# Unread TensorE products in waits of a decoder layer's front and end

**Profile.** How to read it: one execution, slowest core, us unless ns; L and a number is a source line. 1 busy time by engine, 2 the same in 40 slices (tenths; PEclk the granted TensorE clock), 3 DMA queues, 4 the chain that set the end, 5 groups by cost and what they waited for, 6 DMA issues and landing times.

```text
span 223.4 us, 4678 instructions; the slowest of 8 cores (221.1 to 223.6 us)
## 1 busy us (share of the span) xinstructions
PE 177.7 (80%) x1693; PEld 151.8 (68%) x1693; DVE 182.3 (82%) x398; ACT 99.4 (44%) x195; POOL 108.3 (48%) x124
## 2 busy tenths in 40 slices
PE   0296388669979999899999999999999888830812
PEld 0175275456868998799878899999889767620501
DVE  6797998799999979989986677736896798789581
ACT  2485482301175947468426425435423344531310
POOL 4229746839969788198531713650133223260000
PEclk9999855999999999999999999999999999995555
DMA  4993656886834356832530002001000000000001
GB/s 131 249 283 126 168 175 159 197 214 132 240 93 140 98 149 163 233 78 76 120 84 1 3 2 69 1 4 37 3 0 4 0 1 4 0 20 18 0 0 37
DMA packets 24168, 19.62 MB, mean 88 GB/s; under 512 B 16422, under 2 KB 20366, under 8 KB 24146
## 3 DMA queue, kind: packets, MB, share of 16 engines
q1 hardware_dynamic: 23602, 17.89, 30.0%
q0 software_dynamic: 544, 1.44, 2.6%
HBM read 14.30 MB, written 4.51 MB: 84 GB/s over the span
## 4 chain that ended last, share of the span: by engine, by line
PE 39%; DVE 23%; POOL 12%; issue 11%; SPq 5%; DMA 5%; ACT 2%; DVEq 0%; POOLq 0%; ACTq 0%
PE slot L590 11%; PE slot L666 8%; DVE rope L1345 5%; PE slot L648 4%; POOL split L425 3%; DMA sincosT<-in_sinT 3%; PE slot L638 2%; SPq L570 2%; POOL ffn_rows L1072 2%; POOL rope_sums L1103 2%; POOL ffn_rows L1025 2%; PE slot L828 2%; PE slot L614 2%; DVE split L425 2%; PE slot L677 2%
## 5 line engine op out<-in xcount | busy, mean ns | idle before, releaser
L590 PE MATMUL slot<-xT_hi,wqk_hi 128*128 128x200 f16 x80 | 22.9, 286 | 9.1 <-DVE rope L1345 4.6
L666 PE MATMUL slot<-V,probs 101*100 101x68 f32 x256 | 24.9, 250 | 0.0
L666 PEld LDWEIGHTS slot<-V,probs 101*100 101x100 f32 x256 | 24.2, 168 | 0.5 <-issue 0.2
L1345 DVE SCALAR_TENSOR_TENSOR rope<-slot,bqk_scaled,sincosT 128x400 f32<-128x400 f32 x40 | 23.0, 623 | 1.3 <-PE slot L590 1.1
L590 PE MATMUL slot<-xT_lo,wqk_hi 128*128 128x200 f16 x80 | 22.8, 286 | 0.0
L590 PE MATMUL slot<-xT_hi,wqk_lo 128*128 128x200 f16 x80 | 22.8, 285 | 0.0
L1102 POOL TENSOR_TENSOR rope_sums<-rope 128x200 f32<-128x200 f32 x20 | 14.8, 741 | 12.6 <-DVE rope L1345 9.0
L957 ACT ACTIVATE split<-rope_sums 128x400 f16<-128x400 f32 x20 | 10.7, 536 | 17.6 <-POOL rope_sums L1103 15.0
L1072 POOL TENSOR_TENSOR ffn_rows<-ffn_rows 128x512 f32<-128x512 f32 (+2 forms) x8 | 11.6, 1453 | 14.3 <-DVE ffn_rows L1182 14.3
L974 ACT ACTIVATE probs<-slot 101x800 f32<-101x800 f32 x16 | 13.4, 838 | 11.5 <-PE slot L644 11.5
L1089 POOL TENSOR_TENSOR rstd<-var_eps,half 100x1 f32<-100x1 f32 (+1 forms) x10 | 6.9, 686 | 23.8 <-DVE var_eps L1288 23.8
(11 more groups left out here) (242 smaller groups left out, 553.0 us busy)
## 6 DMA issues: line engine op xcount, KB each, us to landing
rotated_qk<-split SPq DMA_DIRECT2D x20, 200.0 KB, 2.8
QA<-rotated_qk SPq DMA_DIRECT2D x32, 100.0 KB, 2.8
XK<-in_woT SPq DMA_DIRECT2D x8, 256.0 KB, 4.8
QA<-in_wqkT SPq DMA_DIRECT2D x6, 256.0 KB, 6.4
XK<-in_wqkT SPq DMA_DIRECT2D x4, 256.0 KB, 8.3
KA<-rotated_qk SPq DMA_DIRECT2D x8, 100.0 KB, 3.1
ffn_rows<-in_w_down SPq DMA_DIRECT2D x2, 352.0 KB, 3.4
XK<-in_wvT SPq DMA_DIRECT2D x2, 256.0 KB, 8.3
```

The costliest lines, as they stand in the source:

```text
L590: ins = pe.matmul(out, a(x), b(y), start=(first and i == 0), stop=(last and i == len(pairs) - 1))
L666: ins = pe.matmul(tile(at, *t)[0:T, n // 4, (n % 4) * W:(n % 4) * W + W], PR[kind][j % 2][0:keys, n * T:(n + 1) * T], v, start=True, stop= ...
L1345: ins = dve.scalar_tensor_tensor(out=rot[:, k, :, h, :], in0=ps[:, 0, h * N:(h + 1) * N].unsqueeze(1).broadcast_to([P, 2, N]), scalar=bqs[ ...
```

**Timings so far.**

| what | value |
|---|---|
| time, median of 3 runs | 228.47 us (227.72 to 234.59) |
| profiled execution, its own time | 226.32 us |
| span of its slowest core (core 3) | 223.6 us; the other cores 221.1 to 223.4 |
| mean granted TensorE clock of the cores | 0.918 to 0.936; core 3: 0.918 |
| busy, PE / DVE / ACT / POOL | 177.7 / 182.3 / 99.4 / 108.3 us |
| chain that ended last, by engine | PE 39%, DVE 23%, POOL 12%, issue 11% |

**Computes.**

```python
def reference(x, ctx_512, ...):
    x = x + attn(layernorm(x))            # qkv + bias, rotate q and k, softmax with a sink, out projection
    x = x + xattn(layernorm(x), ctx_512)  # 16 heads of 16, causal, no bias
    x = x + ffn(layernorm(x))
    return x

def ffn(x, w_gate, w_up, w_down, up_idx, down_idx):
    qx, sx, sc = reorder_quantize(x, up_idx)          # row maximum -> scale, round to fp8
    g, u = qlinear(qx, w_gate), qlinear(qx, w_up)     # 256 -> 704
    t = silu(g) * u
    qt, st, sct = reorder_quantize(t, down_idx)
    return qlinear(qt, w_down)                        # 704 -> 256
```

**Modification.** Ahead of ten units of TensorE's list it issues extra matmuls into the unit's own slot, after the wait for that slot and before the unit's other waits and products; nobody reads what they write, as the unit's first product starts its accumulation anew. For the units at the end each is a product of 400 columns (`idb`, `maskM`, bf16), for those of group 0 one of 200 columns (`xT`, fp16). The numbers are 6 to 8 for `qk` 2 to 7 and for `v` 0 of group 0, and in group 1, 36 for `tT` 0, 2 for `qT` 1 and 24 for `tT` 1.

```diff
+WARM = {(1, ("tT", 0)): 36, (1, ("tT", 1)): 24, (1, ("qT", 1)): 2, (0, ("qk", 2)): 6, (0, ("qk", 3)): 6, (0, ("qk", 4)): 8, (0, ("qk", 5)): 8, (0, ("qk", 6)): 8, (0, ("qk", 7)): 8, (0, ("v", 0)): 8}
+
@@ -696,6 +698,14 @@
             def part(at, g, i, unit):
                 what = unit[0]
+                if at in WARM:
+                    wait(pe, claim(at, *unit))
+                    early = g == 0 and what in ("qk", "v")
+                    for _ in range(WARM[at]):
+                        if early:
+                            pe.matmul(tile(at, *unit)[:, 0, 0:N], xT[1][0][:, 0, 0:P], xT[1][0][:, 0, :], start=True, stop=True)
+                        else:
+                            pe.matmul(tile(at, *unit)[0:T, 0, 0:4 * T], idb[0:T, 0:T], maskM[:], start=True, stop=True)
                 if what in ("xT", "qk", "v", "ctxT", "xq", "xk", "xv", "qT", "G", "U", "tT", "D"):
                     ps, done = tile(at, *unit), full_sem(at, *unit)
```

**Predicted.** It took TensorE, where the change acts, to wait mostly for VectorE and lose its clock in those waits. 2.0 us from the end and 0.6 from the front made 2.6 us: 225.9 us, range 223.6 to 228.8.

**After the run.** The kernel now needs 0.67% less time.

The changed kernel takes 226.55 us (median of 20 runs, 225.27 to 228.13), the kernel before 228.22 us in the same comparison: ratio 0.9933, 95% interval 0.9908 to 0.9958, or 1.5 us less (0.67% of 228.2). The profiled execution took 225.86 us; its slowest core (core 3) has a span of 224.0 us, the others 219.9 to 223.9. The mean granted clock of the cores was 0.918 to 0.936 before and is 0.973 to 0.992 now.

What follows compares the result with a forecast made beforehand.

Steps and rivals of the forecast that it cites:

- 2.0 from the end: End: gate and up products, last down products and turns together save 2.0 us, all on the path, if the clock holds.
- 0.6 from the front: Front: projection on the chain speeds up if the clock stays up; counted as 0.6 us after limits from VectorE and later stages.
- fit into TensorE's waits of 8.0 and 4.5 us: End: at full clock 36 products take 6 us and 24 take 4 us, within the waits for the late turns.
- the gate and up products fall from 2.57 to 1.6 us: End: if the clock holds, gate and up products on the chain fall from 2.57 to about 1.6 us.
- the last down products from 1.67 to 0.95: End: if the clock holds, the last down products fall from 1.67 to about 0.95 us.
- the turns by 0.3: End: the turns give 0.3 us more, counted in the 2.0 us sum.
- its slower case: End: clock falls in 2 idle us; 24 products take 8 us, last turn 3.5 us late; about 231.5 us, or 229.
- VectorE caps the gain at 1.4: Front: VectorE, busy 3.55 of those 5 us, can come forward by 1.4 us at most.
- delay the real ones by 0.7 us: Front: extra products delay real ones by 0.7 us; costs little, as VectorE reads these tiles one unit later and has slack.

Runs made afterwards that it cites:

- run 36: Not a separate run: in the changed kernel (226.55 us, ratio 0.9933 to the kernel before) TensorE had executed the 36 extra products ahead of the first late turn.

**Why the prediction was right in direction and too large in size.**

The kernel got faster, as forecast, and its 226.55 us lie inside the stated range of 223.6 to 228.8. The forecast was 2.6 us less, 2.0 from the end and 0.6 from the front; measured were 1.5 us (ratio 0.9933, 0.9908 to 0.9958). **The main cause of the gain is TensorE's clock in the last 25 us: from VectorE's first scaled gate rows of the last two sequences to the end ("the end" below) the cores take 23.2 us in the mean instead of 24.2.** With the extra products of the end alone the kernel measured a ratio of 0.9955 (0.9913 to 0.9997). The other 0.5 us of the 1.5 is not placed.

- *The sets of 36 and 24 extra products fit into TensorE's waits of 8.0 and 4.5 us for the two late turns (the transposes of the last quantised rows).* Right on seven cores: 36 products took 6.3 us, 24 took 4.3, and 1.8 and 0.3 us of wait were left on the profiled core. On core 2 the 24 began at half clock, took 5.0 us and held up the turn by 0.3 us.
- *If the clock holds, the gate and up products fall from 2.57 to 1.6 us, the last down products from 1.67 to 0.95, the turns by 0.3: 2.0 us.* This is the step that failed, in its condition. The last down products came to 0.97 us on six cores (1.65 and 1.39 on the other two, where the clock fell again behind the 24), and the clock did not hold between the sets: on seven of eight cores it fell between the first set and the second, ahead of the gate products or among them, and on the profiled core these and the up products took 2.34 us. On the one core where it held there (core 0), the end took 22.4 us. With the remaining gaps filled too (46, 5, 3, 28 and 4 products, nothing in the front) the gate products and the up products took 0.8 us each, and the end 22.5 us on all eight cores. So the sum for a held clock was nearly right in size, 1.7 us instead of 2.0: the first late turn, if counted in, is not on the path, as the turn behind it waits for VectorE. The prediction used the 2 us that the 36 products leave idle only for its slower case, and not in the sum.
- *The front gives 0.6 us: if the clock stays up, 4.65 us of projection fall to about 2.4, and VectorE caps the gain at 1.4.* Not found where the front ends, and sized from one core; the total neither shows nor excludes it. The front's products alone measured 0.998 (0.9949 to 1.0011), and VectorE reached its first instructions behind the changed part (the cast of the sink rows) at 45.0 us in the mean, before at 45.2, with the whole change at 45.3. The condition held in part: in the changed kernel the clock was 1.00 from 25 to 35 us on every core, but from 35 to 40 us, where that projection runs, it was 0.66 to 0.69 on three cores, the profiled one among them, and the projection took 4.21 us there. Nor would more clock have helped: with twice the extra products it was 1.00 on every core up to 40 us, and the cast came at 45.3 us. The first scores wait for rotated rows that are stored and loaded back, a path that ended at 43 to 43.5 us on a core with the clock at 0.50 from 30 to 35 us and on one with it at 1.00. The profiled core was one of two whose clock stayed at 0.50 from 35 to 40 us, with its projection as the later arm; on it the cast came 0.5 us earlier with the change (45.3 instead of 45.8), on the others there was less or nothing to gain.
- *The extra products of the front delay the real ones by 0.7 us, which costs little, as VectorE reads these tiles one unit later and has slack.* Right that it costs little, but the slack is TensorE's: VectorE was busy 4.94 and 4.96 us of the 5 from 20 to 25 and from 25 to 30. With twice as many products the cast came at 45.3 us. That kernel, with nothing at the end, even took 225.67 us (ratio 0.9938, 0.9903 to 0.9972), as good a time as the whole change, with a stretch from 72 to 117 us that is 1.1 us shorter and without the waits for loads in it; the reason of that was not found. So the front's effect on the total may run through such waits, and the 0.2% or so between the whole change and the end alone can't be assigned.
- *Slower, if the clock falls in the 2 us that the 36 products leave idle, and the 24 products start at half clock and take 8 us.* The clock fell, but the rest did not happen at that size: the worst core of the changed kernel is the one with 5.0 us. With these 24 alone, behind a stretch at half clock, the real products ahead of them had brought the clock back or did so soon after, and the turn was late by at most about 0.4 us (one core); the kernel measured 0.9983 (0.9944 to 1.0022). A milder form of it was seen with the gaps filled further: on two cores of one execution the clock had dropped before the set of 46, which then held up the turn by over 1 us.

The Trainium skill (TensorE: Matmul & The Clock Gate, section What's actually happening) states that the lower clock is the default and activity releases it. The traces agree: the clock came back under real products (gate and up products at 0.50, then, on three cores, 24 extra products all at full rate), and in the changed kernel's profiled core it fell after the engine had been busy 2.42 of 5 us in short pieces. With the gaps filled further the engine was busy 4.86 of the same 5 us and the clock held.

**What to carry to other kernels.**

Price a clock-keeping product by the real work that runs behind it, and check every gap on the way there: here 24 products just ahead of the last work earned 0.74 us, while 36 ahead of a first wait, and two behind it, earned 0.27, as the gaps between gave the clock away again. Leave room as well: a set of 46 that filled its wait held up the real work by over 1 us where the products ahead of it ran late. Read the granted clock on every core before sizing a gain: one core's low stretch was not the others'. And before speeding up an engine, follow the waits of its readers to the end: at the front a store and a load back ended last on half the cores before the change already, whatever the clock.

**What the runs showed of the hardware.**

- The clock can fall without a long idle gap: in the changed kernel TensorE had run 36 products without a pause, then stood for 1.8 us and worked 2.42 of 5 us in short pieces, and the granted clock went to 0.66 over the next 5 us. Only the two levels appear in the durations: four products of 352 columns in a row take 1.38 or 0.77 us, and 1.15 where the clock fell among them.
- The same stretch does not keep the clock on every core: between the 24 products and the last down products of the changed kernel TensorE pauses, makes a short turn and pauses for 0.9 us. The down products ran at the full level on six cores (0.96 us), also on the one whose first pause was the longest (1.3 us), and wholly or in part at the half level on two (1.65 and 1.39 us, first pauses of 0.7 and 0.5 us).
- The eight cores of one execution drop at different moments: in the kernel before, the granted clock from 35 to 40 us was 0.50 on two cores, 0.69 and 0.74 on two, and 0.97 to 1.00 on four, with the same instructions.
- All eight cores ran extra products at the full level at once, from 200 to 205 us of the changed kernel (1.00 on every core).
